# Graph-attention stage: per-supertile row loads issued by the scalar engine's queue instead of the sync queue, and one more semaphore step on the vector engine

**Profile.** The page is one execution under the profiler, slowest core; times in us unless marked ns, Lnnn a source line. Parts: engine busy times, 40 slices in busy tenths (PEclk is TensorE's granted clock), DMA queues, the critical chain, the costliest instruction groups (busy, mean ns, idle before and its releaser), DMA issues. The chain is left out here.

```text
span 4640.7 us, 89397 instructions
## 1 busy us (share of the span) xinstructions
PE 3960.4 (85%) x24603; PEld 3556.4 (77%) x24603; DVE 3077.7 (66%) x7115; ACT 1754.6 (38%) x3672; POOL 2184.2 (47%) x2101
## 2 busy tenths in 40 slices
PE   7499999999999996699799677777777489999993
PEld 3399999999999995699688566666666478888883
DVE  4588888888888885655433323333331489999997
ACT  2244444444444442444322000000000278989971
POOL 0154445444444440100000377777777078777881
PEclk9699999999999997799899656666665589999996
DMA  3166555555566650000344333333333123233326
GB/s 90 57 173 168 167 166 168 167 167 168 166 168 167 167 165 8 26 16 1 125 150 151 120 105 105 104 105 104 104 104 106 26 65 77 59 73 69 64 48 118
DMA packets 228619, 505.71 MB, mean 109 GB/s; under 512 B 54819, under 2 KB 96825, under 8 KB 222184
## 3 DMA queue, kind: packets, MB, share of 16 engines
q0 software_dynamic: 116736, 313.66, 24.5%
q1 hardware_dynamic: 111698, 189.81, 15.3%
HBM read 432.27 MB, written 71.01 MB: 108 GB/s over the span
## 5 line engine op out<-in xcount | busy, mean ns | idle before, releaser
L584 POOL DMA_INDIRECT big<-table,e_idx x784 | 763.9, 974 | 973.7 <-DVE e_idx L673 440.7
L937 POOL DMA_INDIRECT big<-table,e_idx x784 | 746.8, 953 | 944.9 <-DVE e_idx L973 706.4
L955 PE MATMUL psum<-e_near_hot,big 128*128 128x64 f32 x3136 | 606.6, 374 | 271.1 <-issue 187.4
L955 PEld LDWEIGHTS psum<-e_near_hot,big 128*128 128x128 f32 x3136 | 584.4, 285 | 305.0 <-issue 225.2
L2428 POOL DMA_INDIRECT g_S<-gsrc,g_idx x512 | 654.4, 1278 | 211.7 <-issue 164.8
L651 ACT ACTIVATE e_hT_hi<-psum 128x256 fp32r<-128x256 f32 x784 | 302.0, 385 | 897.9 <-PE psum L603 897.9
L681 DVE TENSOR_TENSOR big<-psum,big 128x512 f32<-128x512 f32 x784 | 539.7, 688 | 40.4 <-PE psum L603 27.2
L997 DVE TENSOR_TENSOR big<-big,psum 128x128 f32 x196 | 56.6, 289 | 666.1 <-PE psum L955 544.4
L615 PE MATMUL psum<-e_w_hi,e_hT_lo 128*128 128x256 f32 x1568 | 443.3, 283 | 0.0
L615 PE MATMUL psum<-e_w_lo,e_hT_hi 128*128 128x256 f32 x1568 | 441.5, 282 | 0.0
L615 PE MATMUL psum<-e_w_hi,e_hT_hi 128*128 128x256 f32 x1568 | 440.8, 281 | 0.0
(11 more groups left out here) (399 smaller groups left out, 9169.5 us busy)
## 6 DMA issues: line engine op xcount, KB each, us to landing
big<-in_attr_t SPq DMA_DIRECT2D x392, 128.0 KB
g_rest<-gpart SPq DMA_DIRECT2D x128, 256.0 KB, 3.4
big<-table,e_idx POOLq DMA_INDIRECT x1568, 2.8
table<-C SPq DMA_DIRECT2D x26, 896.0 KB
table<-n_rows SPq DMA_DIRECT2D x24, 896.0 KB
experts<-g_region SPq DMA_DIRECT2D x15, 560.0 KB
g_S<-gsrc,g_idx POOLq DMA_INDIRECT x512
table<-n_rows SPq DMA_DIRECT2D x25, 224.0 KB
```

The lines of the kernel that those rows point to most:

```text
L584: pool.indirect_dma_start(G[:, j % 2, q, :], None, table, bass.IndirectOffsetOnAxis(idx[:, j, q:q + 1], 0)).then_inc(s[f"G_in{j % 2}{q}"], 16)
L937: pool.indirect_dma_start(G[:, j % n, q, :], None, c.table1, bass.IndirectOffsetOnAxis(idx[:, j, q:q + 1], 0)).then_inc(s[f"G_in{j % n}"], 16)
L955: last = pe.matmul(acc[:, b, :], G[:, j % n, q, b * 128:(b + 1) * 128], onehot[:, q, :], start=q == 0 and (b == 0 or s is sems[1]), stop=q ...
```

**Starting point.**

- median of 3: 4640.13 us (4640.04 to 4642.47)
- the profiled execution's own time: 4642.47 us
- its span in the profile: 4640.7 us
- TensorE busy: 3960.4 us (85%)
- vector engine busy: 3077.7 us (66%)
- scalar engine busy: 1754.6 us (38%)
- GpSimd busy: 2184.2 us (47%)

**Task.**

```python
h = (x_flat @ W_gat).reshape(M, HEADS, NUM_EXPERTS)
a_src = (h * att_src).sum(-1)
a_dst = (h * att_dst).sum(-1)
e = jax.nn.leaky_relu(a_src[src] + a_dst[dst], negative_slope=0.2)
e_max = jax.ops.segment_max(e, dst, num_segments=M)
ee = jnp.exp(e - e_max[dst])
denom = jax.ops.segment_sum(ee, dst, num_segments=M)
alpha = ee / (denom[dst] + 1e-16)
msg = h[src] * alpha[:, :, None]
agg = jax.ops.segment_sum(msg, dst, num_segments=M).reshape(M, HEADS * NUM_EXPERTS) + b_gat
scores = _layernorm(agg, ln_gamma, ln_beta).reshape(M, HEADS, NUM_EXPERTS).mean(1)
...
for ei in range(NUM_EXPERTS):
    g = jnp.where(topk_i == ei, w, 0.0).sum(-1)
    hh = jax.nn.gelu(x @ W1[ei] + b1[ei], approximate=False)
    out = out + g[..., None] * (hh @ W2[ei] + b2[ei])
```

**Change tried.** The row loads (`load_part`) are issued by the scalar engine's program: two ahead of the first one-hots, two behind them, and then one at the end of each step of a supertile, behind the one-hots `rows(n + 1)`. The sync queue's program becomes a plain loop over experts and groups: it loads the next expert's first weights once the last hidden activations are made, the second weights once the last group's rows are kept, and stores each group's rows as soon as they are kept; it no longer steps by supertile. In the vector engine's program the last operation of `pick` counts up the engine's own step semaphore; the engine then waits for that count and raises `e_ready`, for which the scalar engine waits, by an instruction of its own.

```diff
--- before.py
+++ after.py
@@ -2429,7 +2429,7 @@
                                                 bass.IndirectOffsetOnAxis(idx[:, j, 0, q:q + 1], 0)).then_inc(w_in[j], 16)
 
         def weigh_edges(dve):
-            STEPS_E = 4
+            STEPS_E = 5
 
             def indices(k, j):
                 c.fence(dve)
@@ -2464,7 +2464,9 @@
                 dve.wait_ge(s["e_steps"], n * STEPS_E + 3)
                 dve.tensor_tensor(x, x, m, ALU.subtract).then_inc(s["e_steps"], 1)
                 dve.wait_ge(s["e_steps"], n * STEPS_E + 4)
-                dve.tensor_scalar(x, x, 0.0, None, ALU.min).then_inc(s["e_ready"], 1)
+                dve.tensor_scalar(x, x, 0.0, None, ALU.min).then_inc(s["e_steps"], 1)
+                dve.wait_ge(s["e_steps"], n * STEPS_E + 5)
+                dve.sem_inc(s["e_ready"], 1)
 
             def last_hot(k, j):
                 n = k * ROW_SLOTS + j
@@ -2612,44 +2614,28 @@
             load_w1(sp, 0)
             load_w2(sp, 0)
 
-            def load_part(n, j):
-                if not (isinstance(n, int) and n < 2):
-                    sp.wait_ge(s["turned_ready"], n - 1)
-                c.fence(sp)
-                sp.dma_start(part_in[:, j, :], c.gpart[bass.ds(n, 1), :].broadcast_to([128, SUP * 128])).then_inc(
-                    s[f"part_in{j}"], 16)
-
-            def store_rows(e, g):
-                sp.wait_ge(y_kept, (e * NG + g + 1) * GROUP + 2)
-                for a, b in ROWS:
-                    c.fence(sp)
-                    sp.dma_start(c.experts[bass.ds(e, 1), g * GC:(g + 1) * GC].rearrange("a (t p) d -> p (a t) d", p=TP)[a:b],
-                                 y[a:b, SLOTS[g], :, :]).then_inc(y_stored[SLOTS[g]], 16)
-
-            def do_step(n, e, g, step):
-                if not (isinstance(n, int) and n + 4 >= GSUP):
-                    load_part(n + 4, (n if step is None else step) % 2)
-                if e is None:
-                    return
-                last_one = isinstance(e, int) and e == E1 - 1
-                if (g, step) == (NG - 1, 0) and not last_one:
-                    sp.wait_ge(h_ready, (e + 1) * NG * H + 4)
-                    c.fence(sp)
-                    load_w1(sp, e + 1)
-                if (g, step) == (0, 0) and not (isinstance(e, int) and e == 0):
-                    sp.wait_ge(y_kept, e * NG * GROUP + 2)
-                    c.fence(sp)
-                    load_w2(sp, e)
-                    store_rows(e - 1, NG - 1)
-                if step == 1 and g and not last_one:
-                    store_rows(e, g - 1)
-
-            for n in range(4):
-                load_part(n, n % 2)
-            program(sp, do_step)
+            def expert(e, more):
+                for g in range(NG):
+                    if more and g == NG - 2:
+                        sp.wait_ge(h_ready, (e + 1) * NG * H + 4)
+                        c.fence(sp)
+                        load_w1(sp, e + 1)
+
+                    sp.wait_ge(y_kept, (e * NG + g + 1) * GROUP + 2)
+                    if more and g == NG - 1:
+                        c.fence(sp)
+                        load_w2(sp, e + 1)
+                    if not more:
+                        continue
+                    for a, b in ROWS:
+                        c.fence(sp)
+                        sp.dma_start(c.experts[bass.ds(e, 1), g * GC:(g + 1) * GC].rearrange("a (t p) d -> p (a t) d", p=TP)[a:b],
+                                     y[a:b, SLOTS[g], :, :]).then_inc(y_stored[SLOTS[g]], 16)
+            with sp.Fori(0, E1 - 1) as e:
+                expert(e, True)
+            expert(E1 - 1, False)
             for j in range(3):
                 sp.wait_ge(y_stored[j], 32 * ((E1 - 1) * USES[j] + 1))
-            sp.wait_ge(y_kept, E1 * NG * GROUP + 2)
             for e, t0, t1 in ((0, 0, NT), (1, 0, EARLY), (1, EARLY, NT), (2, 0, NT)):
                 if t0:
                     sp.wait_ge(s["used"], GSUP + 2)
@@ -2778,6 +2764,13 @@
                 act.activation(hot[:, j, 0:ON_ACT, :], off_row, ACT.Relu, scale=-1.0,
                                bias=c.ones[:, 0:1]).then_inc(s["hot_ready"], 1)
 
+            def load_part(n, j):
+                if not (isinstance(n, int) and n < 2):
+                    act.wait_ge(s["turned_ready"], n - 1)
+                c.fence(act)
+                act.dma_start(part_in[:, j, :], c.gpart[bass.ds(n, 1), :].broadcast_to([128, SUP * 128])).then_inc(
+                    s[f"part_in{j}"], 16)
+
             def do_step(n, e, g, step):
                 j = (n if step is None else step) % 2
                 if not (isinstance(n, int) and n == GSUP - 1):
@@ -2792,8 +2785,14 @@
                         keep(*past[:2], q)
                 if not (isinstance(n, int) and n == GSUP - 1):
                     rows(n + 1, 1 - j)
-
+                if not (isinstance(n, int) and n + 4 >= GSUP):
+                    load_part(n + 4, j)
+
+            load_part(0, 0)
+            load_part(1, 1)
             rows(0, 0)
+            load_part(2, 0)
+            load_part(3, 1)
             for n in range(H):
                 gelu(0, 0, n)
             weights(0, 0)
```

**Forecast.** The prediction took the vector engine to bound the last stage, busy 190.20 of 200 us. It added 18 us for the semaphore step and nothing for the loads: 4640 + 18 = 4658 us, range 4639 to 4686 us.

**After the run.** The edit cost 0.77% of the run time.

The changed kernel takes 4676.7 us (median of 6, 4675.43 to 4678.52), the kernel before, timed beside it, 4641.3 us (4638.77 to 4642.86). The ratio is 1.0077, 95% interval 1.0064 to 1.009: the change makes the kernel 35 us slower. The forecast was slower, by 18 us.

The account below looks back on a forecast made before the run.

Parts of the forecast that it names:

- the extra step: Vector engine, once a supertile: wait for L2467's end plus separate increment, 0.10 to 0.20 us, likeliest 0.14; 128 x 0.14 = 18 us.
- the vector engine sets the pace: Last stage, 128 supertiles: vector engine busy 190.20 of 200 us, so what its stream gains is added to the time.
- the issue on the scalar engine's queue is hidden behind its Relu: Scalar engine's queue: 0.33 us load issue fits behind the 1.08 us Relu; unhidden, 0.3 to 0.4 us a supertile.
- a load is issued only 2 us later than before: Part loads on the scalar engine's queue: some 2 us later, about 10 us left before use, no gain or cost.
- the earlier read-back does no harm: Sync queue: read-back of expert rows starts earlier, but already ended before the vector engine needed it; no time counted.
- fewer entries on the sync queue could give a few microseconds back: Sync queue at expert borders: less queueing saves a few microseconds; with the extra step free, 4634 us; faster 8%.

**Why the prediction was right in direction and too small.**

The main cause of the measured 35 us is the vector engine's extra semaphore step. With that step alone the kernel takes 4669.1 us against 4641.8 us, 27 us more. The other part is that the row loads come late: with the loads and the sync queue's new loop alone it takes 4652.9 us, 11 us more. The two add up to 38 us, the measured change is 35 us. The profiles show where the two overlap: the added waits for row loads are 17.7 us with the loads alone and 12.1 us in the changed kernel, where the slower vector engine leaves a load 5.4 us from issue to use in the median, not 4.8.

The measured 4676.7 us lies inside the forecast range of 4639 to 4686 us, but in part by the range's width. Its upper end was not added up from terms, the extra step was priced 9 us too low, and the late loads, 11 us, had been put at nothing.

**That the vector engine sets the pace, so that what is added to its stream is added to the time: right.** Before, it was busy 190.2 us of 200 us in the stage and waited almost nowhere. With the semaphore step alone the average time from the small operation L2467 to the spreading operation grows by 0.236 us, and the stage by 30.1 us, which is 127 times that.

**That the extra step costs 0.14 us per supertile, 18 us in all: mis-sized; it is 0.24 us, and 27 us.** The prediction counted a wait for the end of L2467, an increment and the register work of the one-hot behind it, and estimated the whole without a row for the increment or the register work. In the kernel before, that register work ran while L2467 executed (4112.36 to 4112.53 us), and the one-hot started 0.20 us behind the start of L2467:

```profile
L2473 DVEq FUSED_REGOPS  x1: 57/57/57, 4112.4 to 4112.4; - x1
```

The queue's entries for three lines of the kernel after, between 4111.6 and 4112.7 us, show what happens instead: the increment (L2469), the next wait (L132, a helper's line that stands ahead of the one-hot in either kernel), the register work and then the one-hot itself, one after the other, all behind the end of L2467 at 4111.62 us:

```profile
L2469 DVEq EVENT_SEMAPHORE  x1: 21/21/21, 4111.7 to 4111.7; - x1
```

```profile
L132 DVEq EVENT_SEMAPHORE  x1: 21/21/21, 4111.8 to 4111.8; - x1
```

```profile
L2475 DVEq FUSED_REGOPS  x1: 64/64/64, 4111.8 to 4111.8; - x1
L2475 DVE TENSOR_SCALAR g_hot<-g_wide,g_rest x1: 383/383/383, 4112.0 to 4112.0; 128x314 fp32r<-128x314 f32 x1
```

The increment lasts 21 ns in this view, but the next queue instruction starts 0.12 us after it starts, and the one-hot another 0.19 us later. What was missed is this time between queue instructions. With the wait alone and no separate increment, the gap from L2467 to the one-hot is 0.33 us and the cost 9 us. There the other wait (L132) still ran beside L2467, and only the register work stands behind its end at 4112.52 us:

```profile
L132 DVEq EVENT_SEMAPHORE  x1: 50/50/50, 4112.4 to 4112.4; - x1
```

```profile
L2474 DVEq FUSED_REGOPS  x1: 71/71/71, 4112.6 to 4112.6; - x1
```

The increment makes the gap 0.53 us and costs 18 us more: 0.12 us until the next queue instruction starts, and another 0.07 us because that one, the wait of L132, now comes behind the end of L2467 too. A gap longer by 0.33 us costs 0.24 us, since the one-hot behind it is shorter by 0.09 us.

Most of the cost lies in the place and not in the instructions: with both put one operation later, where the engine has the one-hot to execute meanwhile, the kernel takes 4645.8 us, 4 us more than before. The page "Perfetto Trace Analysis" of the Trainium skill (section "Sequencer-only Instruction (DRAIN, etc)") says that such an instruction is waited for in the sequencer, and that the next one is fetched only when its semaphore update has been pushed, outside the reported duration; the 21 ns and 0.12 us above agree with it.

**That the issue on the scalar engine's queue is hidden behind its Relu: right.** In the changed kernel the Relu and an issue stand so:

```profile
4107.87 1.08 ACT L2764 ACTIVATE g_hot<-g_region,ones 128x942 fp32r<-128x942 f32 x1
...
4108.14 0.34 ACTq L2771 DMA_DIRECT2D g_rest<-gpart  x1
```

With the loads issued there, no extra semaphore step and the read-back held, the stage from the first spreading operation to the last grew by 6.9 us, less than the 9.4 us of added waits for row loads, so nothing is left over for the issuing. With all 128 loads issued by the scalar engine earlier in its step, and the read-back held, the kernel takes 4639.4 us against 4641.6 us.

**That a load is issued only 2 us later than before, with 10 us left, and so costs nothing: wrong, and the step that failed.** The scalar engine's step for a supertile issues the load about a whole supertile later than the sync queue did: the median time from issue to use fell from 12.2 us to 5.4 us in the changed kernel, and at worst was 3.2 us, with a median landing of 3.3 us. That suffices in most supertiles, but not where bigger transfers are under way. Just behind the second weights of the next expert (512 KB) and two stores of expert rows, 2.2, 1.1 and 2.1 us are lost at the three borders between experts. At the end the vector engine loses 5.7 us in two waits, and a row load needed up to 9.6 us to land: there the read-back of the expert rows now starts 53 us before the last spreading operation (4597.9 us), where it started 23 us before it (4559.3 us). Its issues, before and after:

```profile
4536.33 29.58 SPq L2657 DMA_DIRECT2D g_region<-experts  x6
```

```profile
4544.93 58.31 SPq L2643 DMA_DIRECT2D g_region<-experts  x6
```

With the loads alone the kernel takes 4652.9 us, 11 us more than before; with the read-back held until they have landed the waits at the end vanish (4648.7 us); with the loads also issued some 4 us earlier all but the first two waits vanish and the cost is gone (4639.4 us). Weights and stores were not moved apart, so which of them delays the load at a border is open. The page "DMA: Bandwidth & Descriptors" of the Trainium skill (section "Issuing engines are not separate DMA queues") says that transfers issued by different engines share the same 16 DMA engines; the trace agrees: a load on the scalar engine's queue, issued 1.6 us behind weights on the sync queue's, was used only 5.5 us after its issue, and the vector engine stood waiting for the last 2.16 us of that.

**That the earlier read-back does no harm because it ended in time before: wrong twice.** It was judged by its own deadline, not by what it would delay. And in the kernel before it did not end in time: the last of it landed at 4595.6 us, by the trace's record of its semaphore, 2.7 us after the vector engine had finished the operation ahead of the sum that reads it (L2904). In the changed kernel it landed at 4623.6 us, 7.3 us before the engine was there. The vector engine's wait for that sum, before and after:

```profile
DVE X L2904 <- DVEq L2898: 3.8, 1, 3.8
```

```profile
DVE X L2903 <- DVEq L2897: 0.6, 1, 0.6
```

**That fewer entries on the sync queue could give a few microseconds back: hardly seen.** In the profiles, the changed kernel is 2.3 us shorter ahead of the first spread, but 0.8 us of that is there before the new loop begins (the transfer of L2154 is issued at 3704.1 us, not 3704.9). It is 3.8 us shorter behind the last spread, and 3.1 us of that is the shorter wait for the read-back shown above. The sync queue's new loop is not needed for it: with the semaphore step alone, where that queue is as before, this wait is 0.6 us too and the end 3.3 us shorter.

**What to carry to other kernels.**

On the engine that sets the pace, let the last operation raise the semaphore itself; if an engine must wait for its own result, put the wait where it still has a long operation queued: here that cost 4 us and not 27. When a prefetch moves to another engine's program, work out from the two timelines how long it is issued before its use in the new order, and compare that with its landing time beside the largest other transfers, not with its median. A free slot in the new engine's queue says nothing of that.

**What the runs showed that I had not expected.**

- A separate semaphore increment that lasts 21 ns in the profile holds the vector engine's queue 0.12 us, and adds 0.20 us to a gap in which the queue is already behind.
- The same wait and increment cost 27 us or 4 us in 128 supertiles, by their place alone.
- The one-hot behind the gap became shorter by itself (0.385 us on average, from 0.472), which gave back about a quarter of the added idle time. In the kernel before, 103 of the 128 one-hots ended 0.14 to 0.15 us behind the end of a GpSimd gather that ran beside them (one of 0.54 us behind a gather that ended 0.39 us into it). With the semaphore step alone the one-hot starts 0.33 us later, so that the gather mostly ends within its first 0.19 us, and 1 of 128 is stretched. That the gather causes the stretching was not tried.
